# Forming V's input in place on GpSimd in an RWKV-and-experts kernel

## The diff under test

GpSimd gets a `front` stage, with one instruction in slot 9: once VectorE has written the shifted rows for v, it adds h to them in place, 128 partitions by 512 float32. TensorE waits for that sum and takes one matmul for each block of V, four a tile in place of eight. A new semaphore, `v_in_ready`, orders the two.

```diff
-            "shift_ready d1_ready d1t_ready k_ready k_sb r_ready r_sb ruk_ready v_ready v_sb d2_ready rate_ready w_ready "
+            "shift_ready v_in_ready d1_ready d1t_ready k_ready k_sb r_ready r_sb ruk_ready v_ready v_sb d2_ready rate_ready w_ready "
...
+            def front(slot_no, n, q, b):
+                if slot_no == 9:
+
+                    pool.wait_ge(S["shift_ready"], NF * n + 3)
+                    g.tensor_tensor(shifted[:, 2, :], shifted[:, 2, :], hT[:, q, 1:TILE + 1], ALU.add).then_inc(S["v_in_ready"], 1)
+
...
-            tile_steps(pool, TILES, early, None, mid, tail, rear, late)
+            tile_steps(pool, TILES, early, front, mid, tail, rear, late)
...
                 if lv == 0:
 
+                    pe.wait_ge(S["v_in_ready"], t + 1)
                     for j in range(SUB):
                         js = slice(j * P, (j + 1) * P)
-                        m.matmul(B4[:, js], hT[:, p, 1 + j * P:1 + (j + 1) * P], wv_s[:, :], start=True, stop=False)
-                        last = m.matmul(B4[:, js], shifted[:, 2, js], wv_s[:, :], start=False, stop=True)
+                        last = m.matmul(B4[:, js], shifted[:, 2, js], wv_s[:, :], start=True, stop=True)
                     last.then_inc(S["v_ready"], 1)
```

## What the kernel has to compute

```python
xx = xshift - x
m = jnp.tanh((x + xx * time_maa_x) @ time_maa_w1).reshape(b, t, 4, LORA_MIX)
mw, mk, mv, mr = jnp.einsum('btfl,flc->fbtc', m, time_maa_w2)
xw = x + xx * (time_maa_w + mw)
xk = x + xx * (time_maa_k + mk)
xv = x + xx * (time_maa_v + mv)
xr = x + xx * (time_maa_r + mr)
r, k, v = xr @ W_r, xk @ W_k, xv @ W_v        # x here is h, the normed and modulated input
...
S = w * S + k v^T                              # scan over the rows, per head
```

## Where the time went without the edit

| what | value |
|---|---|
| time, median of three runs | 961.54 us (959.92 to 970.8) |
| profiled execution | 960.71 us, span 959.0 us, granted clock 0.912 |
| PE busy | 773.8 us (81%) |
| DVE busy | 630.8 us (66%) |
| POOL busy | 595.1 us (62%) |
| ACT busy | 343.9 us (36%) |

### One profiled run, no edit

How to read it: one execution, slowest core, us unless ns; L and a number is a source line. 1 busy time by engine, 2 the same in 40 slices (tenths; PEclk the granted TensorE clock), 3 DMA queues, 4 the chain that set the end, 5 groups by cost and what they waited for, 6 DMA issues and landing times. The chain is left out here.

```text
span 959.0 us, 16182 instructions
## 1 busy us (share of the span) xinstructions
PE 773.8 (81%) x4639; PEld 579.0 (60%) x4639; DVE 630.8 (66%) x2393; ACT 343.9 (36%) x711; POOL 595.1 (62%) x869
## 2 busy tenths in 40 slices
PE   3889988987988888888887721999999999999600
PEld 1456777656756765676666721677777777777500
DVE  1888999898878989979999543244333443344157
ACT  2433444543452445235433221333333343334100
POOL 5234668876777777768787666155555555555644
PEclk9989999999997998999999655899999999999855
DMA  5894000000000000000000001322223223321089
GB/s 135 332 413 158 1 9 21 18 15 18 20 18 11 20 15 20 12 21 17 14 18 24 24 24 37 98 72 75 81 80 83 81 68 97 83 68 51 29 249 276
DMA packets 75510, 69.69 MB, mean 73 GB/s; under 512 B 8879, under 2 KB 67106, under 8 KB 74419
## 3 DMA queue, kind: packets, MB, share of 16 engines
q1 hardware_dynamic: 57778, 47.69, 15.8%
q0 software_dynamic: 9216, 17.07, 5.5%
q10 hardware_dynamic: 8448, 4.20, 1.5%
HBM read 28.48 MB, written 42.53 MB: 74 GB/s over the span
## 5 line engine op out<-in xcount | busy, mean ns | idle before, releaser
L503 POOL DMA_INDIRECT back<-yo,dest x160 | 156.3, 977 | 59.3 <-issue 59.3
L631 ACT ACTIVATE hid<-bank,b_now 128x512 f32<-128x512 f32 x160 | 109.6, 687 | 178.0 <-PE bank L834 177.3
L842 PEld LDWEIGHTS bank<-w2s,hid 128*128 128x128 f32 x1280 | 149.1, 192 | 18.7 <-issue 18.7
L490 POOL DMA_INDIRECT sent<-pay,slot x128 | 133.8, 1045 | 36.1 <-issue 34.6
L734 PE MATMUL scores<-R,K 128*128 128x128 f32 x896 | 134.2, 298 | 22.9 <-DVE R L987 17.8
L734 PEld LDWEIGHTS scores<-R,K 128*128 128x128 f32 x896 | 120.7, 206 | 49.7 <-DVE R L987 30.5
L842 PE MATMUL bank<-w2s,hid 128*128 128x128 f32 x1280 | 149.2, 275 | 0.0
L834 PE MATMUL bank<-gotT,w1s 128*128 128x512 f32 x320 | 145.0, 596 | 0.0
L1108 DVE TENSOR_TENSOR yo<-bank,b_rep 128x512 f32<-128x512 f32 x40 | 27.7, 692 | 174.8 <-PE bank L842 169.4
L447 POOL TENSOR_TENSOR K<-K,total 128x256 f32<-128x256 f32 x96 | 72.1, 751 | 70.4 <-PE scores L734 70.3
L990 DVE COPY_PREDICATED A<-level_mask,scores 128x512 f32<-128x512 uint8 x112 | 99.0, 884 | 3.5
(11 more groups left out here) (181 smaller groups left out, 1432.4 us busy)
## 6 DMA issues: line engine op xcount, KB each, us to landing
sent<-hid SPq DMA_DIRECT2D x8, 1320.0 KB, 18.9
got<-sent SPq DMA_DIRECT2D x40, 264.0 KB, 2.8
back<-hid SPq DMA_DIRECT2D x8, 1024.0 KB, 19.7
hid<-back SPq DMA_DIRECT2D x32, 256.0 KB, 4.5
x_all<-in_attn_query_dram SPq DMA_DIRECT2D x16, 256.0 KB, 2.6
out_dram<-x_all ACTq DMA_DIRECT2D x16, 256.0 KB, 4.2
back<-yo,dest POOLq DMA_INDIRECT x160, 2.3
w1s<-in_ffn_w_dram SPq DMA_DIRECT2D x8, 256.0 KB, 2.9
```

The costliest lines, as they stand in the source:

```text
L490: g.indirect_dma_start(out=sent[:, :], out_offset=bass.IndirectOffsetOnAxis(ap=slot[:, q, k:k + 1], axis=0), in_=pay[:, q, k // TOPK, :], ...
L503: g.indirect_dma_start(out=back[:, :], out_offset=bass.IndirectOffsetOnAxis(ap=dest[:, i % FT, j:j + 1], axis=0), in_=yo[:, q, j, :], in_o ...
L631: a.activation(hid[:, i % 2, f, :], bank[f][:, :], ACT.Gelu_apprx_tanh, bias=b1_now[:, half, f:f + 1]).then_inc(S["gelu_ready"], 1)
L842: last = m.matmul(bank[4 + q][:, j * C:(j + 1) * C], hid[:, q, f, j * P:(j + 1) * P], w2s[:, buf, f, :], start=(f == 0), stop=(f == FB - 1))
```

## Timing with the edit

Slower: a run takes 2.0% more time than it did.

The change makes the kernel slower: the median went from 965.81 us to 983.39 us (four runs each), a ratio of 1.0205 with a 95% interval of 1.0156 to 1.0254. This ratio, and those of the experiments, leave out the slow runs, those over 1.5% above the fastest of their kernel, such as the 989.12 us here. The prediction was 964 us, between 955 and 976.

What follows compares the result with a forecast made beforehand. The prediction held that no engine alone sets the tile step of about 31.6 us. To 961.5 us it added 3 us of GpSimd's addition, less some tenths for TensorE's shorter work: 964 us, 80% between 955 and 976.

Steps and rivals of the forecast that it cites:

- the four removed matmuls are worth next to nothing: V's matmuls in slot 0, where TensorE next waits for GpSimd's K: 14 us removed in all, next to nothing credited.
- the rival in which 14 us come back: If TensorE's queue holds up slot 0 in most steps: 947.5 us; chance of over 1% faster 0.12.
- VectorE hides TensorE's lateness: After K's last level, TensorE's work comes about 1 us later, but VectorE doesn't need level 1's scores before 256.30.
- The sum: Of 1.26 us GpSimd addition a tile, 0.2 to 0.4 us reach the path: 16 x 0.2 = 3 us.
- K's last level: GpSimd's last scaling of K, done at 251.71 us before, was to end near 253.0 behind the addition.
- R of level 1 at 256.30 us: VectorE's level 1 in the step read, said to set the pace and not to need TensorE's scores earlier.
- a late rstd ahead of the second norm: GpSimd's rstd heading the norm's chain, with only 0.53 us to spare, was to be reached by GpSimd's later work.
- The other rival: GpSimd's whole addition lands on the path, 20 us: 981.5 us; chance of over 1% slower 0.24.

## Review

### Why the prediction was wrong

The loop's body holds two tile steps. In the *even* ones VectorE's loop turns just ahead of level 0 of the scan, with over 3 us of idle time there; in the *odd* ones it doesn't. R and K are the two factors that VectorE and GpSimd scale at each level of the scan, and TensorE makes the scores from them. "At like clock" compares steps, or whole runs, with the same granted clock of TensorE.

**The main cause.** The addition on GpSimd costs 1.25 us in every full tile step, more than its own 1.12 us, and by the one pair of runs at like clock 13.7 us in all. With the addition alone, and all matmuls kept, the kernel took 1.0172 of before. It reaches the path by two ways. In the odd steps VectorE is held: R of level 0 took 2.49 us in place of 1.45 us, because GpSimd, later by 1.2 us, was reading K, W and the totals just then; that is 1.04 of the 1.24 us by which the step grew. The pair of R operations ended 0.29 us behind the same GpSimd operation before and after, so GpSimd's lateness passes to VectorE one for one. When GpSimd's operation was made to wait for R, R took 1.26 us and the odd step was shorter by 0.9 us (32.84 to 31.95). In the even steps GpSimd's K of level 5 stands behind the addition and is the last thing that TensorE's scores of level 6 need: they began 0.11 us after that K's end, 1.15 us later in the step than before. VectorE, held 1.78 us at a copy by the same addition, came to level 6 at that very time, so in these steps the late K and the held VectorE cost the same 1.27 us together.

**That the four removed matmuls are worth next to nothing** was right. With the four matmuls taken away and no addition the kernel took 960.48 us, 0.9995 of before, and TensorE's wait for K ahead of its transposes grew from 4.5 to 13.0 us. So the rival in which 14 us come back was off.

**That VectorE hides TensorE's lateness, so that only 0.2 to 0.4 us a tile reach the path** is the step that failed. The sum took VectorE's rows as fixed and moved only GpSimd and TensorE. It had GpSimd right: K's last level ended 1.25 us later in its step, as forecast. But TensorE, late as it was, still waited 0.29 us for VectorE's R before the scores of level 1; what ended last was VectorE itself. The row on which the sum leaned, R of level 1 at 256.30 us, came 1.24 us later in its step. The way by which the sum did let something through, a late rstd ahead of the second norm, was not the one either: in the odd step that rstd still waited 0.52 us for VectorE's `mv` (0.53 before), and TensorE's waits for the norm's `xn` came to 23.5 us in place of 28.3. The sum of 3 us took the low end of its own 0.2 to 0.4; the high end, 6.4 us, would have missed too.

The sign of the hold was on the timeline already: R of level 0 took 1.45 us for two halves of 0.42 us, next to GpSimd's `K<-K,W` and `total<-W`. The Trainium skill has it in SBUF — State Buffer, section "Who interferes with whom": a VectorE instruction with two SBUF inputs contends with a GpSimd instruction that reads SBUF, and the order of issue decides which of the two blocks the other. The trace agrees for R and for the two-input subtraction `gap`, which took 0.72 to 0.82 us in place of 0.15 in the five steps in which it met the addition. R, though, was held through two GpSimd operations in a row. And one-input instructions were held too: in 12 of the 13 additions from 118 us on, an operation of VectorE ended 0.03 or 0.04 us after the addition did, and in seven of them it was a copy or a cast with one SBUF input, held for about 1.8 us.

**The step that was read was one of two kinds.** In the odd step of the prediction GpSimd's K of level 5 was ready 1.15 us before TensorE's scores of level 6 began, and the sum put no delay there. In the even step before it K ended at 214.48 us and the scores began at 214.58 us: no slack at all. With seven short GpSimd operations in the addition's place, which can't hold VectorE for long, an even step still grew, from 32.70 to 34.47 us; K came 0.10 us ahead of the scores, and VectorE waited 1.75 us for them.

**Queue or hold.** Both count. Seven short operations in the same slot cost 1.0108 of before, the one long addition 1.0172, both with all matmuls: about 10 us for the late queue and 6 us more for the long hold, with intervals that overlap (1.0042 to 1.0175 and 1.0099 to 1.0245), though no run of the one fell among those of the other. The short operations made GpSimd later than the addition does (K of level 5 by 1.5 us in place of 1.1), so this split is an estimate that gives the queue rather too much. Within the kernel with the short operations, odd steps at one clock took 32.10 us where R of level 0 was free and 33.10 us where it was held. Moving work about didn't help: with the addition behind K of level 5 the kernel took 1.0163, and with one send moved too, 1.0208. In the latter the odd step at a clock of 0.95 was again 1.24 us longer, though R of level 0 was free, with R of level 6 held for 2.15 us instead, and the even step at full clock 0.72 us, with R of level 2 at 1.34 us in place of 0.84.

**The size.** The other rival, the whole addition on the path, 981.5 us, came out near the measured 983.39 us, and that is in part luck: it put 1.26 us in each of 16 tiles, 20 us, where eleven full steps lost 1.25 us, 13.8 us, and the rest is put down to the clock. In the profiled executions TensorE's clock was at its lower level, 1.2 GHz, for 75 us of the 15 steps from 21 us on, 44 us before; one even step took 40.5 us at a mean of 0.78, where one at full clock took 33.97. Four matmuls alone left the clock as it was (0.905 to 0.915), so it isn't the missing matmuls by themselves. Why some runs lose more clock than others stays open: the kernel before had runs from 0.897 to 0.919 as well.

### What to carry to other kernels

Work moved to GpSimd isn't free because GpSimd waits elsewhere. In these traces VectorE's instructions with two SBUF inputs stood still while GpSimd's read SBUF, and so did copies, casts and a TENSOR_SCALAR with one input (1.78, 1.82 and 1.06 us in place of about 0.2); three FIND_INDEX8 of 0.16 us, during the addition at 251.61 us, did not. So ask first what VectorE does at that moment and at every later moment that the queue is shifted to. A VectorE instruction that takes 0.7 us in one place and 0.42 us in another, of the same shape, is the sign of it in the profile of before. And where a loop's body holds two steps, read one of each kind before a slack is called slack.

### What the runs showed of the hardware

- VectorE lost to GpSimd more than once in a row: a 64x256 multiplication of 0.42 us, started together with a 0.65 us GpSimd operation, ended only 0.29 us after the *next* one as well, 1.73 us after its start.
- The length of the hold doesn't follow the size of the held: 4 elements a partition took 0.75 us in place of 0.15 us, and a bf16 copy of 8 elements 1.78 us in place of 0.21 us. The record of that copy starts 0.63 us ahead of the record of the addition that it ended with, and the same copy, as far into the same send of GpSimd, took 0.21 us in the kernel before; so GpSimd's record doesn't show from when it holds VectorE.
- A wait more made a step shorter: GpSimd held back until VectorE was through took the odd step from 32.84 to 31.95 us, while the kernel as a whole took 988.09 us, since the even steps lost by it.
- Where its loop turns, ahead of level 0 of even steps, VectorE was idle for 3.4 to 3.7 us in the kernel before and 3.8 to 4.1 us after, with no releaser in the rows; that the turn itself is the cause is inferred from its place. A VectorE that came to it 1.14 us later left it 1.26 us later; with the addition behind K of level 5 and a send moved it came 0.66 us later and left 0.21 us later. So this idle time can't be counted on as slack, nor is it a fixed length.
